# Gathering every tile of a message-passing layer's sources, in loops of single laps

## The chip, the cores and the metric

The kernel runs on one core of a Trainium2 chip. The metric is the device time of one execution in microseconds (us). The kernel before takes 2017.31 us, the median of three runs (2014.84 to 2018.26).

## What is computed

One layer of a graph network with a residual and a layer norm: 12,500 nodes of 64 features, 200,000 edges with 32 features, sorted by their destination `dst`.

```python
msg_in = concatenate([nodes[row], nodes[col], edge_features], -1)     # row = src, col = dst
messages = relu(msg_in @ mW1 + mb1) @ mW2 + mb2
aggregated = segment_sum(messages, col, num_segments=12500)
upd = relu(concatenate([nodes, aggregated], -1) @ uW1 + ub1) @ uW2 + ub2
out = layernorm(x + upd)                                              # over the 64 features
```

## The kernel before

**Tables.** The first product is split by its inputs. At the start TensorE multiplies all nodes by the source part and by the destination part of `mW1`, and SP stores both results in HBM: `src_table` and `dst_table`, 12,800 rows of 128 each. `src_table` goes out in 25 stores, in three pieces (`store_src_table`, L495) between which SP stores and loads small tables of window bases.

**Edges.** A tile is 128 edges, a group is 4 tiles (512 edges), a lap is 8 groups (position `k` = 0 to 7); 391 groups make 49 laps, 0 to 48. The steps for group `g`:

- GpSimd (POOL) gathers the rows of `src_table` for each tile with one indirect DMA (`gather`, L296 to L308): 128 indices from `slot_idx` in SBUF, 128 rows of 512 bytes into a slot of `ag`. There are 8 slots, so POOL may be up to 8 groups ahead; it waits for `s_pre` when a slot is still unread.
- SP loads a window of 96 rows of `dst_table` and the edge features.
- VectorE (DVE) makes the one-hot matrix `oh` of the group's destinations (`one_hot`, L395: `iota` compared with `rel`, both in SBUF), TensorE transposes it, ScalarE copies it to SBUF (`copy_oh`, L376).
- TensorE makes the hidden values of destination and edge (`hidden`, L344), DVE adds the gathered rows (`add_source`, L409), ScalarE applies relu (L387), TensorE sums over the window (`aggregate`, L361 and L365), and DVE adds the window's sums and counts into `agg_t` and the upper half of `xc` (`add_window`, L426 and L427).

In one iteration `k` the VectorE program is: `one_hot(g + 2)`, `add_source(g)`, `add_window(g - 2)`, copies. The order on each engine is the order in which the program is written; engines meet at semaphores.

**The tiles that are not gathered.** In laps 1 to 48 the last two tiles of group `k = 4` are not gathered (`OWN_OF`, L40). For their 256 edges the lap before copies the columns of `x` one by one out of `xc` into `own_x`: in each iteration 16 copies of 64 partitions x 4 bytes on VectorE (L281) and 16 on ScalarE (L293), at addresses that each engine loads from a list in SBUF (`own_places`, L268; two loads of eight registers per iteration, one before and one behind `add_source`). TensorE then multiplies `own_x` by the source weights (L350), two products per lap, and relu is split in two for that group (L384, L385). The list comes from HBM, one row per lap, on SP's queue (L253); the HBM copy of it is stored in the start phase, between the second piece of the `src_table` stores and the loads of the window bases (L918 to L920).

**Laps.** `laps` (L511) writes two laps per turn of a loop, for the two halves of `own_x` and the list. From lap 26 on each lap also updates one chunk of 512 nodes: at `k` = 1 VectorE adds `resid<-resid,c_rows` (L768), at `k` = 3 it does L824, L826 and L776, at `k` = 7 the centring L793 to L800.

Of the kernel before, what the change touches and what calls it, by code (L numbers as in the profile page):

```python
# [39 lines left out]
OWN_OF = (0, 0, 0, 0, 2, 0, 0, 0)  # L40
OWN_TILES = sum(OWN_OF)
OWN = OWN_TILES * P
OWN_N = OWN // UNROLL
OWN_DVE = 16
DVE_AHEAD = 8
ACT_AHEAD = 8
# [9 lines left out]
def build(nc, x_rows, x_t, src_first, src_all, src_own, dst_groups, dst_tiles, edge_t,  # L56
# [4 lines left out]
    u8 = mybir.dt.uint8  # L61
# [7 lines left out]
    with ctx:  # L69
# [16 lines left out]
        own_dram = dram("own_columns", (ITERS + 1, OWN), i32)  # L86
# [24 lines left out]
        x_at = nc.lookup_mloc(xc).addr  # L111
# [25 lines left out]
        own_list = sb("own_list", [1, 2, OWN], i32)  # L137
        own_x = sb("own_x", [D, 2, OWN])
# [5 lines left out]
        own_i = resid[0:ITERS + 1, 3 * GPP * GE - OWN:3 * GPP * GE].bitcast(i32)  # L144
# [38 lines left out]
        s_own = sem("s_own")  # L183
        s_own_4 = sem("s_own_4")
        s_own_list = sem("s_own_list")
        s_own_dve = sem("s_own_dve")
        s_own_act = sem("s_own_act")
# [51 lines left out]
        def gathered_of(k, lap):  # L239

            return 16 * TPG + lap * 16 * gathered_tiles(k)

        def gathered_tiles(k):

            return TPG - OWN_OF[k]

        def has_own(k, lap):

            return OWN_OF[k] > 0 and not (isinstance(lap, int) and lap == 0)

        def fetch_own_list(sp, lap, par):

            sp.dma_start(own_list[0:1, par, :], own_dram[ds(lap + 1, 1), :]).then_inc(s_own_list, 16)  # L253

        def load_own(sp, k, lap, par):

            if k == 5 and not (isinstance(lap, int) and lap == ITERS - 1):
                if not (isinstance(lap, int) and lap == 0):
                    sp.wait_ge(s_own_dve, lap * UNROLL)
                    sp.wait_ge(s_own_act, lap * UNROLL)  # L260
                fetch_own_list(sp, lap + 1, 1 - par)

        def own_listed(eng, k, lap):

            if k == 0:
                eng.wait_ge(s_own_list, (lap + 1) * 16)

        def own_places(et, k, lap, par, a, b):  # L268

            if a == b or isinstance(lap, int) and lap == ITERS - 1:  # L270
                return []
            at = k * OWN_N
            return nc.values_load_multi_w_load_instructions(
                own_list[0:1, par, at + a:at + b], engines=(et,), min_val=x_at, max_val=x_at + 4 * (N_NODES - 1),
                skip_runtime_bounds_check_because="the address of a node's column in xc")[1]

        def own_columns(k, lap, par, a, places, copy, s_done):

            at = k * OWN_N + a
            for n, place in enumerate(places):  # L280
                done = copy(own_x[:, 1 - par, at + n:at + n + 1].bitcast(u8),  # L281
                            xc[0:D, :].bitcast(u8)[:, ds(place - x_at, 4)])
            if places:
                done.then_inc(s_done, 1)

        def own_columns_dve(k, lap, par, places):

            own_columns(k, lap, par, 0, places, nc.vector.tensor_copy, s_own_dve)

        def own_columns_act(k, lap, par, places):  # L290

            def copy(to, of):
                return nc.scalar.activation(to, of, ACT.Copy)  # L293
            own_columns(k, lap, par, OWN_DVE, places, copy, s_own_act)

# [37 lines left out]
        def hidden(pe, g, k, lap, par):  # L333
# [7 lines left out]
            own = gathered_tiles(k) if has_own(k, lap) else TPG  # L341
            before_k = sum(OWN_OF[:k])
# [57 lines left out]
        def add_source(g, k, lap):  # L400

            dve = nc.vector
            q = k % 2
            missing = G_END * TPG - T_END if isinstance(g, int) and g == G_END - 1 else 0
            wait(dve, s_gathered[k], gathered_of(k, lap) - 16 * missing)
            wait(dve, s_h, g + 1)
            wait(dve, s_agg, g - 1)
            w = (gathered_tiles(k) if has_own(k, lap) else TPG) * DH
            dve.tensor_tensor(hid[:, q, 0:w], ps_h[q][:, 0:w], ag[:, k, 0:w], ALU.add).then_inc(s_pre, 1)  # L409
# [101 lines left out]
        def laps(eng, lap, open_update, finish, chunk):  # L511


            lap(0, 0, None)
            lap(1, 1, None)
            with eng.Fori(1, UPD_LAP // 2) as i:
                lap(i * 2, 0, None)
                lap(i * 2 + 1, 1, None)
            open_update()
            behind = eng.value_load(path[0:1, 1:2], min_val=0, max_val=NODES)  # L520
            with eng.If(behind < 1):
                for i in range(UPD_LAP, UPD_LAP + 2):
                    lap(i, i % 2, i - UPD_LAP)
                with eng.Fori(UPD_LAP // 2 + 1, (ITERS - 1) // 2) as i:
                    lap(i * 2, 0, i * 2 - UPD_LAP)
                    lap(i * 2 + 1, 1, i * 2 + 1 - UPD_LAP)
                lap(ITERS - 1, 0, CHUNKS - TAIL - 1)
                finish(CHUNKS - TAIL - 1)
                chunk([CHUNKS - 2, CHUNKS - 1])
            with eng.Else():  # L530
                with eng.Fori(UPD_LAP // 2, (ITERS - 1) // 2) as i:
                    lap(i * 2, 0, None)
                    lap(i * 2 + 1, 1, None)
                lap(ITERS - 1, 0, None)
                all_chunks(eng, chunk)
# [334 lines left out]
        def _(pool):  # L870
# [18 lines left out]
            def windowed():  # L889
                for k in range(UNROLL):  # L890
                    gather(pool, UNROLL + k, k, 1, 1, gathered_tiles(k))
                with pool.Fori(1, (ITERS - 1) // 2) as i:
                    for par in range(2):
                        for k in range(UNROLL):
                            lap = i * 2 + par
                            gather(pool, lap * UNROLL + k, k, lap, par, gathered_tiles(k))
                for g in range((ITERS - 1) * UNROLL, G_END):
                    gather(pool, g, g % UNROLL, ITERS - 1, 0, min(gathered_tiles(g % UNROLL), T_END - g * TPG))
# [4 lines left out]
        def _(sp):  # L903
# [3 lines left out]
            sp.dma_start(own_i, src_own).then_inc(s_own, 16)  # L907
# [45 lines left out]
            def windowed():  # L953
                dst_table_stored(sp)

                fetch_own_list(sp, 0, 0)

                def lap(i, par):
                    bases = window_bases(ET.SP, i * UNROLL, UNROLL)
                    for k in range(UNROLL):  # L960
# [5 lines left out]
                        load_own(sp, k, i, par)  # L966
# [27 lines left out]
        def _(act):  # L994
# [11 lines left out]
            def windowed():  # L1006
# [3 lines left out]
                def lap(i, par, c):  # L1010
                    for k in range(UNROLL):
                        g = i * UNROLL + k
                        own_listed(act, k, i)
                        if exists(g + 1):
                            copy_oh(g + 1, (k + 1) % UNROLL)
                        places = own_places(ET.Activation, k, i, par, OWN_DVE, OWN_DVE + ACT_AHEAD)
                        if exists(g):
                            relu(g, k, i)
                        places += own_places(ET.Activation, k, i, par, OWN_DVE + ACT_AHEAD, OWN_N)
                        own_columns_act(k, i, par, places)  # L1020
# [24 lines left out]
        def _(dve):  # L1045
# [20 lines left out]
            dve.wait_ge(s_own, 16)  # L1066
            dve.tensor_scalar(own_i, own_i, 4.0, float(x_at), ALU.mult, ALU.add).then_inc(s_own_4, 1)
# [32 lines left out]
            def windowed():  # L1100
# [9 lines left out]
                def lap(i, par, c):  # L1110
# [4 lines left out]
                    for k in range(UNROLL):  # L1115
                        g = i * UNROLL + k
                        own_listed(dve, k, i)
# [37 lines left out]
        def _(pe):  # L1155
# [17 lines left out]
            def windowed():  # L1173
# [3 lines left out]
                def lap(i, par, c):  # L1177
                    for k in range(UNROLL):
# [10 lines left out]
                        if exists(g):  # L1189
                            hidden(pe, g, k, i, par)  # L1190
# [51 lines left out]
```

## Time and profile before

| | us |
|---|---|
| median of three runs | 2017.31 |
| the profiled execution | 2023.64 |
| its span, first to last instruction | 2021.9 |
| POOL busy | 1500.8 |
| TensorE matmul busy | 1493.5 |
| VectorE busy | 1238.9 |
| ScalarE busy | 1107.6 |

The span lies 1.7 us under the profiled execution's own time, and that execution is 6.3 us longer than the median. Busy time of an engine is the union of its instructions, so that it can be compared with the span. Three engines are busy for about three quarters or less of the span; which of them sets the end is told by the waits.

### The profile page before, as it was taken

How to read it: one execution, taken by the hardware profiler on the slowest of the kernel's cores; microseconds unless marked ns; L12 is line 12 of the kernel's file. 1: busy time of each engine (PE TensorE's matmuls, PEld its weight loads, DVE VectorE, ACT ScalarE, POOL GpSimd, SP SyncE). 2: the span in 40 equal slices, each digit the busy share in tenths (PEclk: the TensorE clock that was granted, in tenths of full speed). 3: DMA queues.
4: the chain of work that ended last, by engine and by line, in shares of the span. 5: the costliest groups of instructions: out<-in, count | busy, mean ns of one | idle time of the engine just before them, and what ended most of it. 6: DMA issues, size and time to landing. Idle time of an engine off the chain costs nothing.

```text
span 2021.9 us, 48214 instructions
## 1 busy us (share of the span) xinstructions
PE 1493.5 (74%) x10272; PEld 1333.0 (66%) x10272; DVE 1238.9 (61%) x7986; ACT 1107.6 (55%) x7077; POOL 1500.8 (74%) x1480
## 2 busy tenths in 40 slices
PE   6778777777787777777767777767677767767776
PEld 5767666666776667666666666656566666656664
DVE  3675655555555555555655666766666667667664
ACT  3475555555555555555555555655555556656552
POOL 1677777777777777777777777777777777777773
PEclk8896777777668776776787878787877878788787
DMA  8832323222222222222222223332223223333331
GB/s 213 236 91 77 79 70 81 76 78 75 74 78 77 75 76 79 75 76 76 78 73 73 76 78 78 81 80 78 79 77 80 75 78 82 80 79 79 80 79 43
DMA packets 172209, 170.21 MB, mean 84 GB/s; under 512 B 71164, under 2 KB 135093, under 8 KB 171845
## 3 DMA queue, kind: packets, MB, share of 16 engines
q0 software_dynamic: 46944, 96.24, 18.4%
q1 hardware_dynamic: 111300, 64.35, 11.6%
q10 hardware_dynamic: 13698, 7.28, 1.7%
q14 instruction: 246, 2.01, 0.3%
q8 instruction: 21, 0.34, 0.1%
HBM read 151.34 MB, written 16.36 MB: 83 GB/s over the span
## 4 chain that ended last, share of the span: by engine, by line
POOL 69%; issue 21%; DMA 5%; DVE 2%; PE 1%; POOLq 1%; ACT 0%; DVEq 0%; SPq 0%; ACTq 0%
POOL ag L305 69%; DMA ag<-src_table,slot_idx 2%; DMA src_table<-ag 1%; DMA dst_table<-picks 1%; DVE hid L409 1%; DMA xc<-x_t 1%; PE bank L470 0%; POOLq L232 0%; DVE own_x L281 0%; POOLq L302 0%; DVE oh L395 0%; PE bank L344 0%; PE bank L747 0%; PE bank L753 0%; DVE picks L491 0%
## 5 line engine op out<-in xcount | busy, mean ns | idle before, releaser
L305 POOL DMA_INDIRECT ag<-src_table,slot_idx x1467 | 1494.2, 1019 | 495.8 <-issue 441.1
L361 PE MATMUL bank<-oh,hid 128*128 128x96 f32 x3128 | 540.9, 330 | 277.6 <-DVE xc L427 270.0
L361 PEld LDWEIGHTS bank<-oh,hid 128*128 128x128 f32 x3128 | 493.2, 240 | 321.9 <-ACT hid L387 236.5
L293 ACT ACTIVATE own_x<-xc 64x4 uint8 x6144 | 629.1, 190 | 0.4
L387 ACT ACTIVATE hid<-hid 128x512 f32<-128x512 f32 x343 | 215.9, 629 | 752.9 <-DVE hid L409 752.6
L344 PE MATMUL bank<-picked,picks 128*128 128x128 f32 x3128 | 589.9, 343 | 22.5 <-ACT picks L376 7.4
L409 DVE TENSOR_TENSOR hid<-bank,ag 128x512 f32<-128x512 f32 (+1 forms) x391 | 257.6, 659 | 560.3 <-DMA ag<-src_table,slot_idx 522.5
L344 PEld LDWEIGHTS bank<-picked,picks 128*128 128x128 f32 x3128 | 512.2, 246 | 46.6 <-issue 32.3
L281 DVE COPY own_x<-xc 64x4 uint8 x6144 | 484.9, 192 | 12.0
L329 PE MATMUL bank<-ident_bf,oh 128*96 128x128 bf16 x1564 | 195.0, 260 | 158.6 <-DVE oh L395 157.4
L329 PEld LDWEIGHTS bank<-ident_bf,oh 128*96 128x96 bf16 x1564 | 144.1, 152 | 220.1 <-DVE oh L395 194.2
L395 DVE TENSOR_TENSOR oh<-iota,rel 128x384 f32<-128x384 f32 x391 | 213.4, 546 | 90.3 <-issue 82.8
L376 ACT ACTIVATE picks<-bank 96x512 f32<-96x512 f32 x391 | 224.7, 575 | 67.4 <-issue 44.3
L365 PE MATMUL bank<-oh,ones_bf 128*128 128x96 bf16 x1564 | 156.8, 230 | 0.0
L365 PEld LDWEIGHTS bank<-oh,ones_bf 128*128 128x128 bf16 x1564 | 145.3, 123 | 1.3
L426 DVE TENSOR_TENSOR agg_t<-bank,agg_t 128x96 f32 x391 | 100.3, 257 | 51.4 <-issue 15.1
L427 DVE TENSOR_TENSOR xc<-bank,xc 64x96 f32 x391 | 102.2, 261 | 5.6 <-issue 0.2
L350 PE MATMUL bank<-w_src,own_x 64*128 64x128 f32 x192 | 60.1, 403 | 0.0
L753 PE MATMUL bank<-xc,u 128*128 (+2 forms) x50 | 43.0, 961 | 21.4 <-DVE xc L776 21.4
L350 PEld LDWEIGHTS bank<-w_src,own_x 64*128 64x128 f32 x192 | 37.3, 242 | 16.6 <-issue 10.9
L470 PE MATMUL bank<-w_src,xc 128*128 128x128 f32 x200 | 29.9, 323 | 16.6 <-ACT ag L481 8.4
L384 ACT ACTIVATE hid<-bank 128x256 f32<-128x256 f32 x48 | 18.4, 383 | 41.9 <-DVE hid L409 38.8
(62 smaller groups left out, 391.9 us busy)
## 6 DMA issues: line engine op xcount, KB each, us to landing
picks<-edge_t SPq DMA_DIRECT2D x391, 64.0 KB
ag<-src_table,slot_idx POOLq DMA_INDIRECT x1467
picked<-dst_table SPq DMA_DIRECT2D x391, 48.0 KB
src_table<-ag SPq DMA_DIRECT2D x25, 256.0 KB, 4.9
dst_table<-picks SPq DMA_DIRECT2D x17, 256.0 KB, 4.3
xc<-x_t ACTq DMA_DIRECT2D x8, 400.0 KB, 15.4
resid<-x_rows SPq DMA_DIRECT2D x24, 128.0 KB
out<-resid ACTq DMA_DIRECT2D x24, 128.0 KB
```

The lines of the kernel that those rows point to most:

```text
L281: done = copy(own_x[:, 1 - par, at + n:at + n + 1].bitcast(u8), xc[0:D, :].bitcast(u8)[:, ds(place - x_at, 4)])
L293: return nc.scalar.activation(to, of, ACT.Copy)
L305: pool.indirect_dma_start(out=ag[:, k, j * DH:(j + 1) * DH], out_offset=None, in_=src_table, in_offset=bass.IndirectOffsetOnAxis(ap=slot_i ...
L329: last = nc.tensor.matmul(ps_o[q][0:WIN, j * P:(j + 1) * P], half[:, j * WIN:(j + 1) * WIN], ident_bf[:, :], start=True, stop=True)
L344: last = nc.tensor.matmul(ps_h[q][:, j * DH:(j + 1) * DH], picks[:, r, j * P:(j + 1) * P], picked[:, r, :], start=True, stop=j < own)
L361: nc.tensor.matmul(ps_a[q][:, 0:WIN], hid[:, q, j * DH:(j + 1) * DH], oh[:, r, j * WIN:(j + 1) * WIN], start=(j == 0), stop=(j == TPG - 1))
L365: last = nc.tensor.matmul(ps_a[q][:, WIN:2 * WIN], ones_bf[:, :], half[:, j * WIN:(j + 1) * WIN], start=(j == 0), stop=(j == TPG - 1))
L376: act.activation(picks[0:WIN, r, :], ps_o[q][0:WIN, :], ACT.Copy).then_inc(s_oht, 1)
L387: act.activation(hid[:, q, :], hid[:, q, :], ACT.Relu).then_inc(s_relu, 1)
L395: dve.tensor_tensor(oh[:, r, :].rearrange("p (j w) -> p j w", w=WIN), iota[:, None, :].to_broadcast(grid), rel[:, ds(g * TPG, TPG)][:, :, ...
L409: dve.tensor_tensor(hid[:, q, 0:w], ps_h[q][:, 0:w], ag[:, k, 0:w], ALU.add).then_inc(s_pre, 1)
L427: dve.tensor_tensor(cnt, ps_a[q][D:P, WIN:2 * WIN], cnt, ALU.add).then_inc(s_added, 1)
```

## The change

No tile is left out of the gathers any more. The column copies on VectorE and ScalarE, the list of addresses with its store, its loads and the register loads, the products with `own_x` and the split relu go; POOL gathers four tiles in every group. As `own_x` no longer has halves, `laps` writes one lap per turn of the loop on VectorE, ScalarE and TensorE; POOL and SP keep two.

```diff
-OWN_OF = (0, 0, 0, 0, 2, 0, 0, 0)
...
-        def own_columns(k, lap, par, a, places, copy, s_done):
-            at = k * OWN_N + a
-            for n, place in enumerate(places):
-                done = copy(own_x[:, 1 - par, at + n:at + n + 1].bitcast(u8),
-                            xc[0:D, :].bitcast(u8)[:, ds(place - x_at, 4)])
...
             for j in range(TPG):
                 last = nc.tensor.matmul(ps_h[q][:, j * DH:(j + 1) * DH], picks[:, r, j * P:(j + 1) * P],
-                                        picked[:, r, :], start=True, stop=j < own)
-                if j >= own:
-                    if j == own:
-                        pe.wait_ge(s_own_dve, lap * UNROLL)
-                        pe.wait_ge(s_own_act, lap * UNROLL)
-                    last = nc.tensor.matmul(ps_h[q][:, j * DH:(j + 1) * DH],
-                                            own_x[:, par, (before_k + j - own) * P:(before_k + j - own + 1) * P],
-                                            w_src[0:D, :], start=False, stop=True)
+                                        picked[:, r, :], start=True, stop=True)
...
-            if has_own(k, lap):
-                at = gathered_tiles(k) * DH
-                act.activation(hid[:, q, at:], ps_h[q][:, at:], ACT.Relu)
-                act.activation(hid[:, q, 0:at], hid[:, q, 0:at], ACT.Relu).then_inc(s_relu, 1)
-                return
             act.activation(hid[:, q, :], hid[:, q, :], ACT.Relu).then_inc(s_relu, 1)
...
-            lap(0, 0, None)
-            lap(1, 1, None)
-            with eng.Fori(1, UPD_LAP // 2) as i:
-                lap(i * 2, 0, None)
-                lap(i * 2 + 1, 1, None)
+            lap(0, None)
+            with eng.Fori(1, UPD_LAP) as i:
+                lap(i, None)
...
                         for k in range(UNROLL):
                             lap = i * 2 + par
-                            gather(pool, lap * UNROLL + k, k, lap, par, gathered_tiles(k))
+                            gather(pool, lap * UNROLL + k, k, lap, par)
...
             store_src_table(sp, range(4, 10))
-            sp.wait_ge(s_own_4, 1)
-            sp.dma_start(own_dram, own_i).then_inc(s_scratch, 16)
-            sp.wait_ge(s_scratch, 80)
+            sp.wait_ge(s_scratch, 64)
...
                         if exists(g + 2):
                             one_hot(g + 2, (k + 2) % UNROLL)
-                        places = own_places(ET.DVE, k, i, par, 0, DVE_AHEAD)
                         if exists(g):
                             add_source(g, k, i)
-                        places += own_places(ET.DVE, k, i, par, DVE_AHEAD, OWN_DVE)
                         if not (isinstance(g, int) and g < 2):
                             add_window(g - 2, (k - 2) % UNROLL, bases[k])
-                        own_columns_dve(k, i, par, places)
```

VectorE, one iteration inside a loop, before (L395 `one_hot`, L273 the register loads from the list, L409 `add_source`, L426 and L427 `add_window`, L281 the copies; ISA is register work on the sequencer):

```order
L395 TENSOR_TENSOR oh<-iota,rel 128x384
L273 TENSOR_LOAD own_list
L409 TENSOR_TENSOR hid<-bank,ag 128x512
L273 TENSOR_LOAD own_list
L426 ISA
L426 TENSOR_TENSOR agg_t<-bank,agg_t 128x96
L427 ISA
L427 TENSOR_TENSOR xc<-bank,xc 64x96
L281 COPY own_x<-xc 64x4 x16
L395 TENSOR_TENSOR oh<-iota,rel 128x384
```

The same place after (L310 is `one_hot`, L323 `add_source`, L340 and L341 `add_window` in the changed file):

```order
L310 ISA
L310 TENSOR_TENSOR oh<-iota,rel 128x384
L323 TENSOR_TENSOR hid<-bank,ag 128x512
L340 ISA
L340 TENSOR_TENSOR agg_t<-bank,agg_t 128x96
L341 ISA
L341 TENSOR_TENSOR xc<-bank,xc 64x96
L310 ISA
L310 TENSOR_TENSOR oh<-iota,rel 128x384
```

Between `add_source` and the first window sum no register load stands any more, and `one_hot` follows the second window sum directly, where 16 copies stood.

POOL, the end of its loop over two laps and the straight part behind it, before:

```order
L305 DMA ag<-src_table,slot_idx 128x128 x2
L232 REGISTER_ALU
L305 DMA ag<-src_table,slot_idx 128x128 x4
L232 REGISTER_ALU
L305 DMA ag<-src_table,slot_idx 128x128 x8
L892 REGISTER_ALU
L892 COMPARE_AND_BRANCH
L305 DMA ag<-src_table,slot_idx 128x128 x25
```

And after (L234 is the gather, L801 the loop):

```order
L234 DMA ag<-src_table,slot_idx 128x128 x4
L214 REGISTER_ALU
L234 DMA ag<-src_table,slot_idx 128x128 x4
L214 REGISTER_ALU
L234 DMA ag<-src_table,slot_idx 128x128 x8
L801 REGISTER_ALU
L801 COMPARE_AND_BRANCH
L234 DMA ag<-src_table,slot_idx 128x128 x27
```

The group of two gathers now has four, and the last lap has 27 instead of 25.

SP in the start phase, before:

```order
L499 DMA src_table<-ag 128x4x128 x6
L919 DMA own_columns<-resid 50x256
L921 DMA resid<-window_base_f 128x392
L922 DMA spread_row<-window_spread 1x392
```

And after (L413 is the store of `src_table`, L827 the load of the bases):

```order
L413 DMA src_table<-ag 128x4x128 x6
L827 DMA resid<-window_base_f 128x392
L828 DMA spread_row<-window_spread 1x392
```

The store of the list is gone from between the `src_table` stores and the loads behind them.

## Rows read from the trace of the kernel before

**Rows 1.** The page: busy time of each engine, and the chain's shares.

```profile
PE 1493.5 (74%) x10272; PEld 1333.0 (66%) x10272; DVE 1238.9 (61%) x7986; ACT 1107.6 (55%) x7077; POOL 1500.8 (74%) x1480
...
POOL 69%; issue 21%; DMA 5%; DVE 2%; PE 1%; POOLq 1%; ACT 0%; DVEq 0%; SPq 0%; ACTq 0%
```

**Rows 2.** Groups: count, busy us, mean ns of one, idle before and releasers.

```profile
L305 POOL DMA_INDIRECT ag<-src_table,slot_idx x1467 | 1494.2, 1019 | 495.8 <-issue 441.1 <-DMA src_table<-ag 48.9 <-DVE hid L409 5.8
...
L281 DVE COPY own_x<-xc 64x4 uint8 x6144 | 484.9, 192 | 12.0
```

**Rows 3.** Waits: us in total, times, longest.

```profile
DVE hid L409 <- DMA ag<-src_table,slot_idx: 522.5, 258, 3.7
...
DVE oh L395 <- issue: 82.8, 42, 3.9
```

**Rows 4.** Timeline of POOL and VectorE near 1000 us: start, duration, idle before.

```profile
997.36 1.40 POOL L305 DMA_INDIRECT ag<-src_table,slot_idx  x1 [0.30 <-issue]
1000.35 0.69 DVE L409 TENSOR_TENSOR hid<-bank,ag 128x512 f32<-128x512 f32 x1 [2.41 <-DMA ag<-src_table,slot_idx]
1001.18 0.26 DVE L426 TENSOR_TENSOR agg_t<-bank,agg_t 128x96 f32 x1
1002.81 1.44 POOL L305 DMA_INDIRECT ag<-src_table,slot_idx  x1 [0.31 <-issue]
1002.88 0.55 DVE L395 TENSOR_TENSOR oh<-iota,rel 128x384 f32<-128x384 f32 x1
```

**Rows 5.** Timeline near 412 us: a gather that starts amid the copies.

```profile
412.10 1.01 DVE L281 COPY own_x<-xc 64x4 uint8 x12
412.49 0.94 POOL L305 DMA_INDIRECT ag<-src_table,slot_idx  x1 [0.30 <-issue]
```

**Rows 6.** Timeline of the last lap, in which nothing is copied.

```profile
1973.62 0.56 DVE L395 TENSOR_TENSOR oh<-iota,rel 128x384 f32<-128x384 f32 x1
1973.66 1.33 POOL L305 DMA_INDIRECT ag<-src_table,slot_idx  x1 [0.30 <-issue]
...
1980.30 0.94 POOL L305 DMA_INDIRECT ag<-src_table,slot_idx  x1 [0.30 <-issue]
...
1982.89 0.69 DVE L409 TENSOR_TENSOR hid<-bank,ag 128x512 f32<-128x512 f32 x1 [2.70 <-DMA ag<-src_table,slot_idx]
1983.50 0.25 DVE L426 TENSOR_TENSOR agg_t<-bank,agg_t 128x96 f32 x1
1983.76 0.26 DVE L427 TENSOR_TENSOR xc<-bank,xc 64x96 f32 x1
1984.05 0.59 DVE L395 TENSOR_TENSOR oh<-iota,rel 128x384 f32<-128x384 f32 x1
...
1984.05 0.94 POOL L305 DMA_INDIRECT ag<-src_table,slot_idx  x1 [0.30 <-issue]
1996.52 0.94 POOL L305 DMA_INDIRECT ag<-src_table,slot_idx  x1 [0.30 <-issue]
```

**Rows 7.** Timeline of VectorE behind a jump back to the loop's head.

```profile
466.82 0.56 DVE L395 TENSOR_TENSOR oh<-iota,rel 128x384 f32<-128x384 f32 x1 [3.28 <-issue]
467.73 0.69 DVE L409 TENSOR_TENSOR hid<-bank,ag 128x512 f32<-128x512 f32 x1 [0.35 <-issue]
```

**Rows 8.** Timeline of the start: SP's queue, then POOL's first gather.

```profile
34.20 1.00 SPq L919 DMA_DIRECT2D own_columns<-resid  x1
38.46 0.36 SPq L921 DMA_DIRECT2D resid<-window_base_f  x1
...
40.07 12.70 SPq L499 DMA_DIRECT2D src_table<-ag  x15
56.40 1.11 POOL L305 DMA_INDIRECT ag<-src_table,slot_idx  x1 [48.93 <-DMA src_table<-ag]
```

More of the change, by code:

```diff
@@ L39 @@
 TSTEPS = -(-BLOCKS // TB)
-OWN_OF = (0, 0, 0, 0, 2, 0, 0, 0)
[L41 to L46, printed above, removed]
 XPARTS = 8
@@ L53, with build @@
 assert UPD_LAP % 2 == 0 and ITERS % 2 == 1 and (ITERS - 1) * UNROLL < G_END <= GROUPS and 2 * GPP == UNROLL
-def build(nc, x_rows, x_t, src_first, src_all, src_own, dst_groups, dst_tiles, edge_t,
+def build(nc, x_rows, x_t, src_first, src_all, dst_groups, dst_tiles, edge_t,
           mw1, mb1, mw2, mb2, uw1, ub1, uw2, ub2, out):
@@ L60, in build @@
     bf16 = mybir.dt.bfloat16
-    u8 = mybir.dt.uint8
     ALU = mybir.AluOpType
@@ L182, in build @@
         s_flag = sem("s_flag")
[L183 to L187, printed above, removed]
         s_rel = sem("s_rel")
@@ L236, in upper_halves, with gathered_of @@
             return ap.bitcast(bf16).rearrange("p (n two) -> p n two", two=2)[:, :, 1]
[L239 to L275, printed above, removed]
-        def own_columns(k, lap, par, a, places, copy, s_done):
-            at = k * OWN_N + a
-            for n, place in enumerate(places):
-                done = copy(own_x[:, 1 - par, at + n:at + n + 1].bitcast(u8),
-                            xc[0:D, :].bitcast(u8)[:, ds(place - x_at, 4)])
[L283 to L294, printed above, removed]
+        def gathered_of(lap):
+            return 16 * TPG + lap * 16 * TPG
         def gather(pool, g, k, lap, par, tiles=TPG):
@@ L331, in transpose_oh, with hidden @@
             last.then_inc(s_oht_mm, 1)
-        def hidden(pe, g, k, lap, par):
+        def hidden(pe, g, k, lap):
             q, r = k % 2, k % RING
@@ L404, in add_source @@
             missing = G_END * TPG - T_END if isinstance(g, int) and g == G_END - 1 else 0
-            wait(dve, s_gathered[k], gathered_of(k, lap) - 16 * missing)
+            wait(dve, s_gathered[k], gathered_of(lap) - 16 * missing)
             wait(dve, s_h, g + 1)
             wait(dve, s_agg, g - 1)
-            w = (gathered_tiles(k) if has_own(k, lap) else TPG) * DH
-            dve.tensor_tensor(hid[:, q, 0:w], ps_h[q][:, 0:w], ag[:, k, 0:w], ALU.add).then_inc(s_pre, 1)
+            dve.tensor_tensor(hid[:, q, :], ps_h[q][:, :], ag[:, k, :], ALU.add).then_inc(s_pre, 1)
         def next_indices(sp, k, lap, par):
@@ L521, in laps @@
             with eng.If(behind < 1):
[L522 to L527, printed above, removed]
+                lap(UPD_LAP, 0)
+                with eng.Fori(UPD_LAP + 1, ITERS - 1) as i:
+                    lap(i, i - UPD_LAP)
+                lap(ITERS - 1, CHUNKS - TAIL - 1)
                 finish(CHUNKS - TAIL - 1)
@@ L530, in laps @@
             with eng.Else():
[L531 to L534, printed above, removed]
+                with eng.Fori(UPD_LAP, ITERS - 1) as i:
+                    lap(i, None)
+                lap(ITERS - 1, None)
                 all_chunks(eng, chunk)
@@ L890, in windowed @@
                 for k in range(UNROLL):
-                    gather(pool, UNROLL + k, k, 1, 1, gathered_tiles(k))
+                    gather(pool, UNROLL + k, k, 1, 1)
                 with pool.Fori(1, (ITERS - 1) // 2) as i:
@@ L895, in windowed @@
                             lap = i * 2 + par
-                            gather(pool, lap * UNROLL + k, k, lap, par, gathered_tiles(k))
+                            gather(pool, lap * UNROLL + k, k, lap, par)
                 for g in range((ITERS - 1) * UNROLL, G_END):
-                    gather(pool, g, g % UNROLL, ITERS - 1, 0, min(gathered_tiles(g % UNROLL), T_END - g * TPG))
+                    gather(pool, g, g % UNROLL, ITERS - 1, 0, min(TPG, T_END - g * TPG))
             windows_fit(pool, windowed, general_pool)
@@ L1008, in windowed, with lap @@
                 copy_oh(0, 0)
-                def lap(i, par, c):
+                def lap(i, c):
                     for k in range(UNROLL):
                         g = i * UNROLL + k
-                        own_listed(act, k, i)
                         if exists(g + 1):
                             copy_oh(g + 1, (k + 1) % UNROLL)
-                        places = own_places(ET.Activation, k, i, par, OWN_DVE, OWN_DVE + ACT_AHEAD)
                         if exists(g):
                             relu(g, k, i)
-                        places += own_places(ET.Activation, k, i, par, OWN_DVE + ACT_AHEAD, OWN_N)
-                        own_columns_act(k, i, par, places)
                         if before(c) and k == 0:
@@ L1065, in _ @@
                                      ).then_inc(s_base, 1)
-            dve.wait_ge(s_own, 16)
-            dve.tensor_scalar(own_i, own_i, 4.0, float(x_at), ALU.mult, ALU.add).then_inc(s_own_4, 1)
             dve.wait_ge(s_base, 1)
@@ L1108, in windowed, with lap @@
                 dve.wait_ge(s_zero_pool, XPARTS // 2)
-                def lap(i, par, c):
+                def lap(i, c):
                     if isinstance(i, int) and i == 0:
@@ L1175, in windowed, with lap @@
                 transpose_oh(pe, 0, 0)
-                def lap(i, par, c):
+                def lap(i, c):
                     for k in range(UNROLL):
@@ L1189, in lap @@
                         if exists(g):
-                            hidden(pe, g, k, i, par)
+                            hidden(pe, g, k, i)
                         if not (isinstance(g, int) and (g == 0 or g > G_END)):
@@ L1224 @@
         "src_all": src_tiles,
-        "src_own": np.concatenate([np.concatenate(
-            [src_p.reshape(ITERS, UNROLL, TPG, P)[:, k, TPG - OWN_OF[k]:, :].reshape(ITERS, OWN_OF[k] * P)
-             for k in range(UNROLL)], axis=1), np.zeros((1, OWN), src_p.dtype)]),
         "dst_groups": dst_p.reshape(GROWS, GPP * GE),
```

11 lines of the change are left out of this document (removed).

## The prediction

> **What bounds the kernel now.** I read the page's busy times and chain first. POOL and TensorE are equally busy (1500.8 and 1493.5 us), but the chain is POOL for 69% and "issue" for 21% [rows 1]. The groups by line say what that is: 1467 gathers of 1019 ns, and 441.1 us of idle time between them that waits for nothing; only 5.8 us of POOL's idle time waits for VectorE, 48.9 us is the one wait for the table at the start [rows 2]. The waits show the other side: VectorE's `add_source` waits 522.5 us for the gathers, 258 times [rows 3]. So the kernel is a row of gathers, one behind the other from 56.40 us [rows 8] to 1996.52 us [rows 6], with 25 us behind it. TensorE, VectorE and ScalarE have slack. What the change takes off them is worth nothing in itself; what it does to the gathers is everything.
>
> **A gather's two prices.** In the last lap the gathers start at 1984.05 and, ten later, at 1996.52 [rows 6]: 1.247 us from start to start, 0.943 busy and 0.304 idle. The mean over all is 1.019 + 0.304. Of the 1467 gathers 1222 take 0.94 to 0.96 us, and the 245 others up to 1.74 us. They hold the difference: 1467 x (1.019 - 0.943) = 111.5 us. I compared each long gather with what VectorE did then. At 1002.81 a gather takes 1.44 us, and `one_hot` (L395) runs from 1002.88 to 1003.43; at 1973.66 one takes 1.33 us, and `one_hot` runs from 1973.62 to 1974.18 [rows 4, 6]. In both the gather ends 0.81 or 0.82 us behind the end of `one_hot`, as if most of its 0.94 us could only be done then. `one_hot` stands at that place for 192 of the 245, the addition L768, which also reads two SBUF tensors, for 15; at the rest it is just beginning or ending. So a gather that meets a `one_hot` at its start is stretched by (end of `one_hot` - start of gather - 0.12).
>
> The copies don't do that. A gather that starts at 412.49, with copies from 412.10 on, takes 0.94 us [rows 5]. The Trainium skill says otherwise (SBUF — State Buffer, "SBUF: two separate sides"): a VectorE copy from SBUF to SBUF in fp32 takes a two-port mode that keeps GpSimd from writing descriptors until it ends. By that rule the stretch would be the copies' and would go with them, which is the third rival; the row of a gather amid byte copies speaks against it here.
>
> **Part 1, 96 more gathers.** Laps 1 to 48 get two more each. 96 x 1.247 = +119.7 us, all on the path. No wait covers it.
>
> **Part 2, the start.** SP issues the list's store at 34.20 and then waits for its landing until 38.46; only then come the small loads and the last 15 stores of `src_table`, which are issued back to back for 12.70 us and on which the first gather at 56.40 waits [rows 8]. Without the store this moves up by up to 4.3 us, less what the DMA queues are still full of; I take -4 (bounds 0 and -4.3).
>
> **Part 3, copies, lists, products.** 6144 copies on each of VectorE and ScalarE and 192 products vanish. VectorE's 484.9 us [rows 2] lie in time in which it waits for gathers anyway: 0. But they move `one_hot`, which decides which gathers are stretched.
>
> **Part 4, where `one_hot` falls.** Three times are needed, counted from S, the start of a group's last gather.
> (a) `add_source` starts when that gather has landed. At 1982.89 it follows the gather of 1980.30: 2.59. At 1000.35 it follows that of 997.36, stretched by 0.46: 2.53 [rows 4, 6]. Over the 218 groups whose `add_source` plainly waited for its gather (the first starts at 128.79, the last at 1995.31) the middle value is 2.535 with the stretch taken off; a tenth lie under 2.485, a tenth over 2.625.
> (b) From `add_source` to the next `one_hot` it is 2.53 now, 1000.35 to 1002.88 [rows 4]: a late L426 (+0.83, behind a register load of the list), L427, 16 copies. In the last lap, where lists and copies are already absent, it is 1982.89, 1983.50, 1983.76, 1984.05: +1.16 [rows 6]. The changed loop has exactly that sequence, so I take 1.16.
> (c) Undisturbed gathers start at S + 1.247, + 2.494, + 3.741. So `one_hot` comes at S + 2.535 + 1.16 = S + 3.695, some 0.05 us ahead of the third gather. That is on the edge. One that starts 0.045 ahead stretches the gather (1973.62 against 1973.66); one that starts level with it doesn't and is itself longer, 0.59 (the pair at 1984.05) [rows 6]. I put the edge between the two, 0.03 ahead. Then (a) must be under 2.55, and 61% of the 218 are. Their mean stretch would be 0.36 us (0.56 - 0.12 less a mean lead of 0.08).
>
> By the Trainium skill (the same section) whichever of the two starts first has the port for its whole length; that would put the edge at level starts, 76% instead of 61%, and make 15 us more, 2104. The gather at 1002.81 starts first and is stretched all the same [rows 4], so recorded starts don't decide it, and I keep the value between the two rows.
>
> How many `one_hot`s stand at this place: `k` = 2 to 7 in laps 1 to 25 (150), `k` = 3, 5, 6, 7 in laps 26 to 48 (92; at 2 and 4 an update's work stands before them and moves them clear). 242 x 0.61 x 0.36 = 53 us. `k` = 0 and 1 follow a jump to the loop's head and come at any phase: I add 48 x (0.15 + 0.05) = 10 us, and 4 us for the update's centring, which reads two SBUF tensors near a gather's start in 23 laps. Together 67 us of stretch in place of 111.5, -44.5. Bounds: 14 us if none of the 242 stretches, 103 us if all do.
>
> **Part 5, single laps.** Each jump back leaves VectorE idle for some 3 us (3.28 at 466.82 [rows 7]; the 42 waits of L395 make 82.8 us [rows 3]), and 24 jumps become about 47. VectorE's `add_source` behind the jump is late by about 1 us, the 8 slots of `ag` allow some 35 us, and VectorE has 1.2 us less work per group to catch up with: 0.
>
> **Sum.** Against the profiled execution: 2023.6 + 119.7 - 4 - 44.5 = 2094.8. It is 6.3 us over the median, so the forecast for the median is 2017.3 + 71.2 = **2088.5 us, 3.5% slower**. A part of the added gathers' time is paid back by gathers that are no longer stretched.
>
> **Rivals.**
> 1. *`one_hot` clears the gather nearly always.* If it comes 0.1 us later than in my rows (a register step that the last lap doesn't have), only 14 us of stretch stay: 2017.3 + 119.7 - 4 - 97.5 = 2035.5. For it: the edge is within 0.06 us of my value, and three samples of (b) come from one lap. Against: the sequencer has 0.6 us to prepare each step.
> 2. *It meets the gather nearly always.* 103 us: 2124.5. The same if the edge lies later. A variant: stretch stays 0.076 per gather because the phases rearrange, 2017.3 + 119.7 + 7.3 - 4 = 2140.
> 3. *The copies own the stretch* and it goes with them, and the start gives its whole 4.3: 2017.3 + 119.7 - 111.5 - 4.3 = 2021.2, no measurable difference. It decides at whether a gather without copies near it is ever stretched; the one at 1973.66 is [rows 6], which speaks against it, and so does rows 5.
> 4. *The jumps become the bound:* 23 more stalls of about 3.3 us reach the gathers, 2088.5 + 76 = 2164.5. It would need VectorE or TensorE to fall seven groups behind; POOL's 5.8 us of waiting for VectorE [rows 2] says that they are far from that.
>
> **Chances.** Forecast, partial stretching (2060 to 2112): 0.52. Rival 1 (2028 to 2060): 0.20. Rival 2 (2112 to 2145): 0.21. Rival 3: 0.04. Rival 4: 0.03. The predicted time is the likeliest case's. The range from 2030 to 2130 takes in the forecast, rival 1 and most of rival 2. About 0.2% (4 us) is what a measurement of this kernel can tell from no change: faster 0.01, same 0.03 (rival 3), slower 0.96.
>
> **What would show each step.** POOL with 1563 gathers and next to no waits; first gather near 52.4 us; mean of a gather 0.943 + 67/1563 = 0.986 us (0.952 in rival 1, 1.009 in rival 2); `one_hot` 1.16 us behind `add_source`; VectorE's "issue" wait before `one_hot` about 47 times. It is wrong if the mean of a gather is above 1.02 or POOL waits for VectorE by tens of us; and the part on phases is wrong if long gathers appear without an instruction with two SBUF inputs at their start.

## The result

The changed kernel takes 2083.1 us, the median of eight runs (2076.59 to 2087.72), against 2017.76 us of the kernel before (2014.84 to 2024.21): 3.2% slower, ratio 1.0318 with a 95% interval of 1.0301 to 1.0335. Forecast were 2088.5 us. The profiled execution has a span of 2091.6 us, where before had 2021.9.

### The profile page after: what moved, and what is told of

It reads as the page before. It is cut to its first block, busy times and chain, and to the rows that moved or that the text cites. A ratio compares the mean times of both kernels' runs of the same rounds, so it can differ in the third digit from the quotient of the medians.

```text
span 2091.6 us, 33931 instructions
## 1 busy us (share of the span) xinstructions
PE 1445.8 (69%) x10080; PEld 1317.6 (63%) x10080; DVE 779.0 (37%) x1841; ACT 491.4 (23%) x885; POOL 1545.8 (74%) x1576
## 4 chain that ended last, share of the span: by engine, by line
POOL 71%; issue 22%; DMA 3%; PE 2%; POOLq 1%; DVE 1%; ACTq 0%; ACT 0%; SPq 0%; DVEq 0%
POOL ag L234 71%; DMA src_table<-ag 1%; DMA dst_table<-hid 1%; PE bank L384 1%; POOLq L214 1%; PE bank L271 0%; POOLq L231 0%; ACTq L900 0%; DMA dst_table<-picks 0%; PE bank L281 0%; DVE hid L405 0%; DMA ag<-src_table,slot_idx 0%; PE bank L656 0%; PE bank L662 0%; DMA picks<-edge_t 0%
## 5 line engine op out<-in xcount | busy, mean ns | idle before, releaser
L234 POOL DMA_INDIRECT ag<-src_table,slot_idx x1563 | 1539.2, 985 | 521.6 <-issue 475.7
L281 PE MATMUL bank<-oh,hid 128*128 128x96 f32 x3128 | 560.8, 336 | 583.1 <-ACT hid L302 582.7
L281 PEld LDWEIGHTS bank<-oh,hid 128*128 128x128 f32 x3128 | 489.1, 238 | 662.4 <-ACT hid L302 568.3
L323 DVE TENSOR_TENSOR hid<-bank,ag 128x512 f32<-128x512 f32 x391 | 270.5, 692 | 1197.3 <-DMA ag<-src_table,slot_idx 1183.5
L302 ACT ACTIVATE hid<-hid 128x512 f32<-128x512 f32 x391 | 246.1, 629 | 1529.6 <-DVE hid L323 1529.6
L271 PEld LDWEIGHTS bank<-picked,picks 128*128 128x128 f32 x3128 | 532.2, 256 | 6.0 <-issue 6.0
L310 DVE TENSOR_TENSOR oh<-iota,rel 128x384 f32<-128x384 f32 x391 | 221.9, 568 | 48.6 <-issue 28.6
L258 PE MATMUL bank<-ident_bf,oh 128*96 128x128 bf16 x1564 | 196.4, 264 | 26.8 <-DVE oh L310 26.8
L341 DVE TENSOR_TENSOR xc<-bank,xc 64x96 f32 x391 | 102.3, 262 | 5.3
L340 DVE TENSOR_TENSOR agg_t<-bank,agg_t 128x96 f32 x391 | 97.0, 248 | 0.6 <-PE bank L285 0.4
L384 PEld LDWEIGHTS bank<-w_src,xc 128*128 128x128 f32 x200 | 29.1, 237 | 14.7 <-issue 8.9
L669 PE MATMUL bank<-u,dst_i 128*128 128x64 f32 x196 | 33.6, 328 | 0.0
L656 PE MATMUL bank<-agg_t,w_pad 128*128 (+2 forms) x50 | 29.7, 684 | 2.6 <-DVE resid L677 2.6
L669 PEld LDWEIGHTS bank<-u,dst_i 128*128 128x128 f32 x196 | 30.7, 238 | 0.6 <-ACT dst_i L693 0.6
L384 PE MATMUL bank<-w_dst,xc 128*128 128x128 f32 x200 | 24.6, 288 | 4.6 <-ACT ag L395 2.4
```

The costliest lines, as they stand in the source:

```text
L234: pool.indirect_dma_start(out=ag[:, k, j * DH:(j + 1) * DH], out_offset=None, in_=src_table, in_offset=bass.IndirectOffsetOnAxis(ap=slot_i ...
L258: last = nc.tensor.matmul(ps_o[q][0:WIN, j * P:(j + 1) * P], half[:, j * WIN:(j + 1) * WIN], ident_bf[:, :], start=True, stop=True)
L281: nc.tensor.matmul(ps_a[q][:, 0:WIN], hid[:, q, j * DH:(j + 1) * DH], oh[:, r, j * WIN:(j + 1) * WIN], start=(j == 0), stop=(j == TPG - 1))
L310: dve.tensor_tensor(oh[:, r, :].rearrange("p (j w) -> p j w", w=WIN), iota[:, None, :].to_broadcast(grid), rel[:, ds(g * TPG, TPG)][:, :, ...
L323: dve.tensor_tensor(hid[:, q, :], ps_h[q][:, :], ag[:, k, :], ALU.add).then_inc(s_pre, 1)
L340: dve.tensor_tensor(to, ps_a[q][:, 0:WIN], to, ALU.add)
```

## The profile after

Busy times and the chain of the page, where [rows 1] stood:

```profile
PE 1445.8 (69%) x10080; PEld 1317.6 (63%) x10080; DVE 779.0 (37%) x1841; ACT 491.4 (23%) x885; POOL 1545.8 (74%) x1576
...
POOL 71%; issue 22%; DMA 3%; PE 2%; POOLq 1%; DVE 1%; ACTq 0%; ACT 0%; SPq 0%; DVEq 0%
```

VectorE and ScalarE have lost 460 and 616 us of work, and the kernel is slower: neither was the bound. The chain is again a row of gathers. "Stretch" is below, as in the prediction, the time by which gathers take longer than undisturbed ones. Their group, where [rows 2] stood (L234 is the gather in the changed file, L323 `add_source`, L340 and L341 the window sums, L310 `one_hot`), and two waits:

```profile
L234 POOL DMA_INDIRECT ag<-src_table,slot_idx x1563 | 1539.2, 985 | 521.6 <-issue 475.7
...
DVE hid L323 <- DMA ag<-src_table,slot_idx: 1183.5, 380, 4.1
...
DVE oh L310 <- issue: 28.6, 39, 4.5
```

96 more gathers, but the mean fell from 1019 to 985 ns. VectorE's wait for gathers grew from 522.5 us [rows 3] to 1183.5. Now one group in the loop, POOL and VectorE, where [rows 4] and [rows 6] stood (start, duration, idle before):

```profile
601.13 0.95 POOL L234 DMA_INDIRECT ag<-src_table,slot_idx  x1 [0.30 <-issue]
...
604.88 0.95 POOL L234 DMA_INDIRECT ag<-src_table,slot_idx  x1 [0.30 <-issue]
606.14 1.32 POOL L234 DMA_INDIRECT ag<-src_table,slot_idx  x1 [0.30 <-issue]
...
604.91 0.69 DVE L323 TENSOR_TENSOR hid<-bank,ag 128x512 f32<-128x512 f32 x1 [3.19 <-DMA ag<-src_table,slot_idx]
605.52 0.25 DVE L340 TENSOR_TENSOR agg_t<-bank,agg_t 128x96 f32 x1
605.78 0.26 DVE L341 TENSOR_TENSOR xc<-bank,xc 64x96 f32 x1
606.08 0.56 DVE L310 TENSOR_TENSOR oh<-iota,rel 128x384 f32<-128x384 f32 x1
```

`one_hot` comes 1.17 us behind `add_source`, 0.06 us ahead of the third gather, and that gather takes 1.32 us. In another group it comes 0.04 us ahead and catches nothing (the gather takes 0.95 us); it is itself 0.63 us long instead of 0.56:

```profile
168.39 0.63 DVE L310 TENSOR_TENSOR oh<-iota,rel 128x384 f32<-128x384 f32 x1
...
168.43 0.95 POOL L234 DMA_INDIRECT ag<-src_table,slot_idx  x1 [0.30 <-issue]
```

The first gather and VectorE behind a jump, where [rows 8] and [rows 7] stood:

```profile
52.69 1.11 POOL L234 DMA_INDIRECT ag<-src_table,slot_idx  x1 [45.21 <-DMA src_table<-ag]
...
591.61 0.56 DVE L310 TENSOR_TENSOR oh<-iota,rel 128x384 f32<-128x384 f32 x1 [0.53 <-issue]
```

The gathers start 3.7 us earlier; a jump costs VectorE half a microsecond (0.9 in the laps with updates), not three.

**The sum, against the spans.** 2021.9; + 119.7 for 96 gathers at 1.247; - 3.7 at the start; stretch 111.5 -> 61.4, so - 50.1; + 3.5, because an undisturbed gather takes 0.9455 us in this execution instead of 0.943 (1563 times). That is 2091.3, and the span is 2091.6. The agreement is closer than the terms are: read straight from the two traces, the gathers' busy time grew by 45.0 us and the pauses between them by 29.4, 1.3 us more than the terms for them say, and the time behind the last gather fell from 24.4 to 23.4 us.

This profiled execution is a long one for the changed kernel, 10.3 us over its median. The stretch differs between executions: with two laps per turn of the loop (experiment 9), whose program differs in nothing else, the span is 2074.6 us and the stretch, counted in the same way, about 46 us.

## Experiments

Most of the following concern the stretch, the term on which the forecast leaned hardest; experiments 9 and 10 are on the loops and on the start. Each comparison has its own runs of the kernel before.

**1. Take the second SBUF input away, in the changed kernel.**

```diff
-        iota = sb("iota", [P, WIN])
...
+        iota = banks[6][:, 0:WIN]
```

> The kernel after, with iota kept in a PSUM bank instead of SBUF, so that one_hot reads one SBUF tensor instead of two; nothing else moves. Theory (two SBUF inputs of VectorE hold back a gather that starts then): the 61 us of stretched gathers shrink to some 5, mean of a gather 0.95 us instead of 0.985, time 2083 - 57 = 2026 us. Rival (stretch comes from the DMA side or from any VectorE work): one_hot still stands at the same phase, mean 0.985, 2083 us.

Measured: 2031.34 us (before 2017.13 in the same comparison), ratio 1.0065 (1.0049 to 1.0082).

```profile
L234 POOL DMA_INDIRECT ag<-src_table,slot_idx x1563 | 1477.7, 945 | 522.2 <-issue 475.8 <-DMA src_table<-ag 46.1 <-DVE hid L323 0.3
...
630.41 0.56 DVE L310 TENSOR_TENSOR oh<-bank,rel 128x384 f32<-128x384 f32 x1
...
630.50 0.94 POOL L234 DMA_INDIRECT ag<-src_table,slot_idx  x1 [0.30 <-issue]
```

The mean is 945 ns, the price of an undisturbed gather, with the order of VectorE's work as it was. `one_hot` also stands where it stood and is as long as it was: 114 of them still start 0.042 to 0.30 us ahead of a gather, as at 630.41, and none stretches it. Between 1477.7 and 1539.2 us busy lie 61.5 us. Some 4 us of that are the longer undisturbed gather of the execution above, the rest is stretch. About 3 us are left, nearly all at places where another instruction that reads two SBUF tensors, `resid<-resid,stat` of the centring (L709), has just started when a gather does: 12 of its 13 gathers are stretched (the one that starts at 1216.56 takes 1.18 us, with L709 from 1216.50 to 1216.92). VectorE instructions with one input in PSUM don't do that: in the kernel before, `add_source` runs across the start of a gather 64 times and the second window sum (L427) 118 times, and none of those gathers is stretched. So the stretch came from instructions that read two SBUF tensors, above all `one_hot`, and from nothing on the DMA side.

The time fell by less than the trace shows, 51.8 us between the medians. By this difference I estimate that the stretch of the changed kernel's median execution is some 10 us smaller than that of its profiled one. Without it the times also lie closer together, 2030.9 to 2032.0 us in four runs against 2076.6 to 2087.7 in eight.

**2. The same in the kernel before, copies and all.**

> The kernel before, with iota in PSUM. Theory: of the 112 us of stretch some 12 stay (those of L768, which reads two SBUF tensors), mean of a gather 0.95 us, time 2017.5 - 100 = 1917 us. Rival (the column copies hold GpSimd back): the copies are all still there, so 2017 us and mean 1.019.

Measured: 1915.16 us (before 2017.13), ratio 0.9491 (0.9475 to 0.9508): 5% faster than the kernel before and 8% faster than the changed one.

```profile
L305 POOL DMA_INDIRECT ag<-src_table,slot_idx x1467 | 1386.5, 945 | 495.6 <-issue 433.5 <-DMA src_table<-ag 48.7 <-DVE hid L409 13.4
L281 DVE COPY own_x<-xc 64x4 uint8 x6144 | 493.3, 192 | 12.0
```

6144 copies are still made, and a gather takes 945 ns. (Of the 12 us of stretch that I expected to stay with L768 only 2 to 3 did.) So the copies stretch nothing by themselves. That is the verdict on the third rival, and on the Trainium skill's rule (SBUF — State Buffer, "SBUF: two separate sides") that an fp32 copy from SBUF to SBUF keeps GpSimd from writing its descriptors: these copies, which move 4 bytes per partition as uint8, don't show it.

**3. Move `one_hot` by a tenth of a microsecond.**

```diff
                             add_window(g - 2, (k - 2) % UNROLL, bases[k])
+                            dve.memset(pause[D:P, k, :], 0.0)
```

> The kernel after, with one small memset of partitions 64 to 127 between the window sums and one_hot, whose only use is to move one_hot. Theory: one_hot comes about 0.12 us later, behind the start of the third gather in nearly all groups, and clears it: stretch 61 -> about 6, 2028 us. Rival (whatever starts during a gather disturbs it): no gain, 2083 us or more.

Measured: 2037.3 us (before 2017.13), ratio 1.0096 (1.0076 to 1.0116), mean of a gather 949 ns. An instruction that does nothing useful, 0.11 us long and 390 times executed, makes the changed kernel 46 us faster. 264 `one_hot`s now start within 0.3 us behind a gather's start, or less than 0.042 us ahead of it, and none of them stretches it; the 21 that do start earlier.

**4. The same memset on partitions 0 to 63.**

> The same memset on partitions 0 to 63. In the trace of before a one_hot that was queued right behind other VectorE work (no idle time) stretched gathers even when it started up to 0.17 us behind them, one that followed the window sum after 0.03 us idle didn't. Theory, if that is a matter of being queued and not of the copies: one_hot comes gapless behind this memset, within that limit in nearly all groups: about 290 x 0.4 = 116 us of stretch, 2083 + 55 = 2138 us. If only its recorded start counts: as with the upper half, about 2040 us.

Measured: 2031.53 us (before 2017.13), ratio 1.0068 (1.0051 to 1.0086), mean 945 ns.

```profile
605.50 0.11 DVE L1021 MEMSET pause<- 64x64 f32 x1
605.62 0.56 DVE L311 TENSOR_TENSOR oh<-iota,rel 128x384 f32<-128x384 f32 x1
...
605.56 0.94 POOL L235 DMA_INDIRECT ag<-src_table,slot_idx  x1 [0.30 <-issue]
```

My expectation was wrong. In the trace of before `one_hot` caught gathers that had started up to 0.17 us ahead of it, and I had put this down to its being queued without a gap. Here it starts 0.06 us behind the gather, almost gapless behind the memset, and catches nothing.

**5. Two column copies in the memset's place.**

```diff
+                            for n in range(2):
+                                dve.tensor_copy(pause[:, k, n:n + 1].bitcast(mybir.dt.uint8),
+                                                xc[0:D, n:n + 1].bitcast(mybir.dt.uint8))
```

> The kernel after with two column copies of 4 bytes (as the 16 of before, results unused) between the window sums and one_hot. a_pause_lower has shown that a memset ahead of one_hot doesn't move the edge at which a gather is caught. One_hot comes about 0.14 us later, 0.09 us behind the third gather's start. If it is the copies ahead that let one_hot catch gathers which started up to 0.17 us before it: nine of ten are stretched, by 0.5 us: 2083 - 61 + 135 = 2157 us. If the copies don't matter: as with the memset, 2031 us.

Measured: 2075.52 us (before 2014.9), ratio 1.0297 (1.028 to 1.0315), mean 973 ns. Half of each: the time lies between the two expectations. Behind two copies `one_hot` again catches gathers that started up to 0.11 us before it (88 groups, by 0.41 to 0.53 us each), which behind a memset it never does. But in 130 groups it comes 0.18 to 0.20 us behind the gather and catches nothing:

```profile
608.16 0.31 DVE L1022 COPY pause<-xc 64x4 uint8<-64x4 uint8 x2
608.39 0.54 DVE L311 TENSOR_TENSOR oh<-iota,rel 128x384 f32<-128x384 f32 x1
...
608.20 0.94 POOL L235 DMA_INDIRECT ag<-src_table,slot_idx  x1 [0.30 <-issue]
```

So copies ahead of `one_hot` do move the edge, by 0.15 to 0.22 us, though they stretch nothing alone. How, these runs don't show.

**6. The kernel before with the memset behind its 16 copies.**

> The kernel before with the memset of partitions 64 to 127 between the 16 copies and one_hot. Theory: one_hot comes some 0.15 to 0.25 us later and no copy runs right ahead of it, so the edge is level with its start again and it clears the gather it caught: stretch 112 -> about 20 us, 2017.5 - 92 = 1925 us. If the copies reach over the memset, or the phases rearrange: between 1960 and 2017.

Measured: 1936.09 us (before 2014.9), ratio 0.9606 (0.959 to 0.9622), mean 961 ns. Nearly four fifths of the 112 us of stretch are gone, and 79 us of the time, with every copy and the two SBUF inputs in place. What is left is mostly 60 `one_hot`s that now start 0.08 to 0.12 us ahead of a gather.

**7. `one_hot` ahead of the window sums.**

```diff
-                        if exists(g + 2):
-                            one_hot(g + 2, (k + 2) % UNROLL)
                         if exists(g):
                             add_source(g, k, i)
+                        if exists(g + 2):
+                            one_hot(g + 2, (k + 2) % UNROLL)
```

> The kernel after with one_hot(g + 2) written behind add_source(g) instead of ahead of it, so ahead of the window sums. Theory: it runs from 0.60 to 1.16 us behind the landing, and ends about when the third gather starts: stretch 61 -> under 10 us, 2030 us. If the order of VectorE's work were on the path, it would get slower instead.

Measured: 2045.6 us (before 2022.11), ratio 1.0123 (1.0091 to 1.0155), mean 954 ns. The stretch fell from 61 to about 16 us, less far than expected: in about 120 of the groups the last 0.15 to 0.5 us of `one_hot` still reach over a gather's start, and the gather is stretched by 0.12 us on average. In 105 others it reaches over by up to 0.14 us and the gather takes its usual time, as in the prediction's formula, in which 0.12 us are free. TensorE now waits 602.8 us for `one_hot`, up from 26.8, and that costs nothing.

**8. The added gathers alone: the kernel before, all tiles gathered, lists and copies kept.**

```diff
         def gathered_tiles(k):
-            return TPG - OWN_OF[k]
+            return TPG
         def has_own(k, lap):
-            return OWN_OF[k] > 0 and not (isinstance(lap, int) and lap == 0)
+            return False
```

> The kernel before with all tiles gathered and no products with own_x, but with lists and column copies still made (their results are not used): the added gathers alone. Theory: 119.7 us for 96 gathers, and one_hot 2.53 us behind add_source, behind 16 copies, near the start of the fifth gather in all groups now: stretch some 140 us instead of 112, 2017.5 + 120 + 28 = 2165 us. Rival (copies are hidden work and phases average out): the stretch per gather stays at 0.076, 2145 us; if copies cost nothing at all, 2083 us as after.

Measured: 2159.16 us (before 2022.11), ratio 1.0686 (1.0651 to 1.0721).

```profile
L305 POOL DMA_INDIRECT ag<-src_table,slot_idx x1563 | 1597.5, 1022 | 525.1 <-issue 475.8 <-DMA src_table<-ag 48.9 <-DVE hid L409 0.3
```

The stretch is 1597.5 - 1563 x 0.943 = 124 us, and about 120 if an undisturbed gather is counted with what it takes in this execution (0.945 us), as above. That is the rival's 119 and not the 140 that I expected; the time lies between the two (137 us over before, where 147.5 and 127.5 were expected). The span of 2153.5 us is 2021.9 + 119.7 + 12. Against the changed kernel this one differs by copies and lists, loops, products and the start. The changed kernel's trace is 61.9 us shorter, 58.3 of it in the gathers' busy time and 3.7 at the start (76 us between the medians). So removing work that hides perfectly well is worth nearly 60 us here, because it moves `one_hot`.

**9. Two laps per turn, without the copies.**

```diff
             lap(0, None)
-            with eng.Fori(1, UPD_LAP) as i:
-                lap(i, None)
+            lap(1, None)
+            with eng.Fori(1, UPD_LAP // 2) as i:
+                lap(i * 2, None)
+                lap(i * 2 + 1, None)
```

(and the same for the laps with updates)

> The kernel after with two laps per turn of the loops on VectorE, ScalarE and TensorE, as before. Both theories: loops are off the path, 2083 us within 8. Open is why the 3 us of idle time at a jump vanished after: if they come with the length of the loop's body, VectorE's issue waits before one_hot return to several us here (between 28.6 us as after and 80 us as before).

Measured: 2081.92 us (before 2022.11), ratio 1.0302 (1.0269 to 1.0334), no difference from the changed kernel. The instruction queue of DMAs, first the kernel before, then the changed one, then this one:

```profile
q14 instruction: 246, 2.01, 0.3%
```

```profile
q14 instruction: 14, 0.11, 0.0%
```

```profile
q14 instruction: 17, 0.14, 0.0%
```

VectorE's issue waits ahead of `one_hot` are 23.1 us; in the laps without updates its idle time there is 0.57 us behind a jump and 0.16 between the two laps of a turn. So the 3 us at a jump aren't a price of jumping, and not of two laps per turn: they go with a loop whose body holds the copies and list loads, and with 2 MB of instructions fetched by DMA. Which of these causes them no run separates.

**10. The list's store moved behind the `src_table` stores, in the kernel before.**

> The kernel before with the store of the address list moved from between the src_table stores to behind them. Theory: the first gather starts some 4 us earlier (52.4 instead of 56.4), and the time falls by 4 us, to 2013.5. Rival: the store is hidden behind the stores ahead of it, 2017.5.

Measured: 2018.46 us (before 2022.11), ratio 0.9983 (0.9966 to 0.9999).

```profile
53.88 1.11 POOL L305 DMA_INDIRECT ag<-src_table,slot_idx  x1 [46.41 <-DMA src_table<-ag]
```

The first gather starts 2.5 us earlier than at [rows 8], not 4. Over all traces it starts at 52.69 to 53.98 us in the seven of the changed kernel and its variants, and at 56.14 to 56.75 in the five of the kernel before that keep the list's store in its place; the 3.7 us of the first pair are the upper end. The time falls by 3.7 us, with an interval from nearly 0 to 7: the sign is likely, the size only the trace tells.

**11. Further the other way: three tiles per lap copied, iota in PSUM.**

```diff
-OWN_OF = (0, 0, 0, 0, 2, 0, 0, 0)
+OWN_OF = (0, 0, 0, 0, 3, 0, 0, 0)
...
-OWN_DVE = 16
+OWN_DVE = 24
...
```

(and a third load of eight registers per iteration on each of the two engines, and iota in PSUM as in experiment 2)

> The kernel before with iota in PSUM and three instead of two tiles per lap copied by column (24 copies on each engine per group). Theory: with the gathers undisturbed a gather costs 1.247 us, so 48 fewer take 60 us off b_psum's 1915: 1855 us. VectorE then has about 3.6 us of work per group of 4.5 us, ScalarE 3.7. Rival: one of the two becomes the bound, POOL waits for VectorE by tens of us, 1915 us or more.

Measured: 1901.33 us (before 2014.9), ratio 0.9446 (0.9422 to 0.9471), the fastest kernel of the study.

```profile
POOL ag L305 <- DVE hid L409: 54.2, 99, 3.4
...
ACT own_x L293 <- issue: 158.2, 332, 0.6
...
DVE hid L409 <- DMA ag<-src_table,slot_idx: 38.0, 50, 1.3
```

1419 gathers of 946 ns. Of the expected 60 us only 14 came, since the rival holds in part: POOL now waits 54.2 us for VectorE, and `add_source` waits for gathers only 38.0 us. ScalarE and VectorE now have idle time ahead of their copies (158.2 us on ScalarE, and none of note in experiment 2), where the register loads of the third list of eight stand; that these loads cause it is read from their place and not tested. The two sides are balanced here.

## Why the prediction was right, point by point

- **The bound.** Right. In the runs without a third tile POOL waits at most 13.4 us for VectorE (experiment 2), and at most 0.9 in the changed kernel and its variants.
- **Part 1, +119.7 us.** Right: experiment 8 adds the 96 gathers with copies and lists kept, and its span grows by them and a little stretch. The price of an undisturbed gather was 2.5 ns too low for this execution, 3.5 us in all; from start to start it takes 1.2508 us here, 1.248 in the traces of before and of experiment 1.
- **Part 2, -4 us.** -3.7 us measured, and about 3 over all traces (experiment 10).
- **Part 3, copies at 0.** Right for their busy time: POOL waits for nothing they delay. Experiment 8 against the changed kernel shows what they did through `one_hot`.
- **Part 4, stretch of 67 us.** 61 us measured in the profiled execution, some 10 us less in the median one by the estimate in experiment 1; its terms:
  - (a) landing: 2.536 us behind the last gather's start in the middle of 359 groups, 2.535 foreseen.
  - (b) `add_source` to `one_hot`: 1.16 to 1.17 us, as foreseen from the one lap without copies. This is the row without which the forecast would have been rival 1.
  - (c) the edge: 0.04 us ahead of the gather, where I had put 0.03. Of 177 `one_hot`s that start 0.042 to 0.30 us ahead of a gather 173 stretch it, of 148 from 0.041 us ahead to 0.30 behind one does, during the start.
  - the count: of 244 `one_hot`s at the foreseen place 140 catch their gather, 57% where 61% were foreseen, by 0.34 us each where I had 0.36: 47 us instead of 53.
  - the rest: 14 us as foreseen, but not quite where. In the laps without updates the `one_hot`s of `k` = 0 and 1 stretch next to nothing (1 of 52). In the laps with updates, where the centring stands ahead of `k` = 0, 15 of 23 stretch a gather at `k` = 0 and 15 of 23 at `k` = 1, 3.4 and 5 us; the centring's own L709 has 16 gathers, 2.9 us.
- **Part 5, single laps at 0.** Right in time, wrong in its picture. I expected 47 jumps of 3 us; they last 0.5 to 0.9 us. This goes with a body without copies and list loads, not with its number of laps (experiment 9).
- **The sum.** +71.2 us forecast against the profiled execution, +69.8 us measured (2093.4 against 2023.6). Between the medians it is 65.3 us, as the profiled execution after lies 10.3 us above its median, that of before 5.9.
- **Rivals.** 1 (2035.5) is what experiment 3 gives, at 2037.3: 0.12 us later, and `one_hot` clears. 2 has no run of its own, but experiment 8 stands nearest to its variant. 3 fell with experiment 2; the rule of the Trainium skill on copies (SBUF — State Buffer, "SBUF: two separate sides") doesn't show in copies of this kind. The other rule of the Trainium skill in the same section, that whichever starts first has the port, would have put the edge at level starts; recorded starts show it 0.04 us ahead, and behind copies 0.11 to 0.17 us later than level. 4 never came near.
- **Luck.** The mechanism was right, but how close the number came was partly luck. `one_hot` stood within hundredths of a microsecond of the edge, and its place rested on three samples of (b) from one lap; 0.12 us more is rival 1 (experiment 3). If the median execution has some 50 us of stretch (the estimate in experiment 1), part 4 was about 15 us too high for it, and yet the difference of the medians misses the forecast by only 5.9; what makes up for the rest no trace shows, as no median execution was profiled.

## What to carry to other kernels

Where a row of indirect gathers is the bound, look at the spread of their durations before counting what an edit adds or removes: here 112 us of 2017 stood in 245 long gathers, and one instruction of another engine, itself off the path, caused nearly all of them (234 end 0.82 us behind its end). Where a VectorE instruction with two SBUF inputs keeps meeting a gather's start, try moving one input to PSUM (here one line, 5%). And when hidden work is removed, ask what moves up behind it and what it will then meet; a change of 0.1 us in the phase of a periodic program was worth 46 us.

## What the runs showed of the hardware

- A gather of 128 rows of 512 bytes takes 0.943 to 0.947 us on GpSimd plus 0.304 us to the next. If a VectorE instruction that reads two SBUF tensors starts more than 0.045 us ahead of it and runs more than about 0.14 us into it, the gather ends 0.82 us behind that instruction's end (`one_hot` and L709 in the changed kernel; between 0.04 and 0.045 us ahead some gathers are held and some not). One with an input in PSUM doesn't hold it up (experiment 1). If `one_hot` starts less than 0.04 us ahead of it, or behind its start, the gather is untouched and `one_hot` itself is up to 0.07 us longer (0.63 instead of 0.56, longest at 0.04 us ahead, and 0.56 again from 0.05 us behind on).
- Behind column copies that edge lies 0.15 to 0.22 us later, behind memsets or window sums it doesn't. Copies alone cost a gather nothing (945 ns among 6144 of them). What links the two is open.
- With iota in PSUM instead of SBUF `one_hot` takes 0.56 us, as before (0.54 to 0.56), and no time was lost elsewhere that the runs could tell.
- A jump to a loop's head left VectorE idle for 3.1 to 3.9 us in a kernel that fetched 2 MB of instructions by DMA, and for 0.5 to 0.9 us in one that fetched 0.1 MB; two laps in its body instead of one made no difference.
